# A graph layer on one core: the same 4 x 1 MB ring of adj as 4 x 2 MB, split in groups of two chunks in place of four

**Profile.** The page is one execution under the profiler, slowest core; times in us unless marked ns, Lnnn a source line. Parts: engine busy times, 40 slices in busy tenths (PEclk is TensorE's granted clock), DMA queues, the critical chain, the costliest instruction groups (busy, mean ns, idle before and its releaser), DMA issues.

```text
span 782.8 us, 10406 instructions
## 1 busy us (share of the span) xinstructions
PE 732.9 (94%) x3200; PEld 586.6 (75%) x3200; DVE 647.3 (83%) x591; ACT 553.1 (71%) x430; POOL 0.2 (0%) x4
## 2 busy tenths in 40 slices
PE   4889999899999999999999999999999999999995
PEld 3668777677778888778677788877778677786774
DVE  4977877878799888878878898888878888879795
ACT  5776767667687776767768686776777667767674
POOL 0000000000000000000000000000000000000000
PEclk9999999999999999999999999999999999999999
DMA  9999999999999999999999999999999999999991
GB/s 353 411 373 373 338 349 360 332 353 355 358 399 360 391 369 364 355 365 345 353 365 340 374 410 350 367 352 388 336 358 347 363 344 360 384 347 354 371 331 64
DMA packets 41883, 277.08 MB, mean 354 GB/s; under 512 B 4624, under 2 KB 4752, under 8 KB 9360
## 3 DMA queue, kind: packets, MB, share of 16 engines
q1 hardware_dynamic: 39424, 272.91, 92.4%
q10 hardware_dynamic: 2448, 4.03, 1.4%
HBM read 272.73 MB, written 4.19 MB: 354 GB/s over the span
## 4 chain that ended last, share of the span: by engine, by line
DMA 46%; DVE 21%; ACT 15%; PE 11%; issue 5%; SPq 1%; ACTq 0%; DVEq 0%
DMA adj_raw<-adj_groups 46%; DVE adj_low L346 19%; ACT adj_high L224 14%; PE y_acc L492 11%; DVE rows L371 1%; SPq L174 0%; ACT rows L282 0%; DVE stats L380 0%; ACTq L238 0%; DVEq L343 0%; PE agg L463 0%; DVE x_low L360 0%; DVE factor L415 0%; DVE square L409 0%; DVE rstd L418 0%
## 5 line engine op out<-in xcount | busy, mean ns | idle before, releaser
L346 DVE TENSOR_TENSOR adj_low<-adj_raw,adj_high 128x2048 fp32r<-128x2048 f32 (+1 forms) x261 | 583.5, 2250 | 117.6 <-ACT adj_high L224 116.2
L224 ACT ACTIVATE adj_high<-adj_raw 128x2048 fp32r<-128x2048 f32 (+1 forms) x261 | 491.2, 1886 | 198.9 <-DMA adj_raw<-adj_groups 178.3
L492 PE MATMUL y_acc<-adj_high,x_high 128*128 128x512 f32 x1024 | 408.7, 399 | 41.7 <-DVE adj_low L346 41.0
L492 PE MATMUL y_acc<-adj_low,x_high 128*128 128x512 f32 x1024 | 400.4, 391 | 0.0
L492 PE MATMUL y_acc<-adj_high,x_low 128*128 128x512 f32 x1024 | 400.0, 391 | 0.0
L492 PEld LDWEIGHTS y_acc<-adj_high,x_high 128*128 128x128 f32 x1024 | 192.7, 188 | 107.7 <-DVE adj_low L346 58.4
L492 PEld LDWEIGHTS y_acc<-adj_high,x_low 128*128 128x128 f32 x1024 | 192.8, 188 | 41.3
L492 PEld LDWEIGHTS y_acc<-adj_low,x_high 128*128 128x128 f32 x1024 | 192.9, 188 | 37.2
L282 ACT ACTIVATE rows<-rows,shift,rstd 128x128 f32<-128x128 f32 x62 | 25.6, 483 | 15.7 <-DVE shift L421 15.7
L371 DVE SCALAR_TENSOR_TENSOR rows<-x_all,keep,rows 128x128 f32<-128x128 f32 x64 | 18.1, 346 | 4.9 <-ACT rows L270 4.9
L463 PEld LDWEIGHTS agg<-weights,y_t 128*128 128x128 f32 x128 | 16.6, 191 | 2.2 <-issue 1.0
(11 more groups left out here) (19 smaller groups left out, 26.2 us busy)
## 6 DMA issues: line engine op xcount, KB each, us to landing
adj_raw<-adj_groups SPq DMA_DIRECT2D x254, 1024.0 KB, 7.1
out_rows<-rows ACTq DMA_DIRECT2D x15, 256.0 KB, 6.8
x_all<-x_rows SPq DMA_DIRECT2D x3, 1024.0 KB, 10.6
adj_raw<-adj_groups SPq DMA_DIRECT2D x4, 512.0 KB, 6.2
x_all<-x_rows SPq DMA_DIRECT2D x2, 512.0 KB, 5.6
out_rows<-rows SPq DMA_DIRECT2D x1, 256.0 KB, 2.0
weights<-w_agg ACTq DMA_DIRECT2D x1, 64.0 KB, 4.0
gate_logits<-gate_w ACTq DMA_DIRECT2D x1, 32.0 KB, 2.9
```

The lines of the kernel that those rows point to most:

```text
L224: nc.scalar.activation(adj_high[:, slot, part], adj_raw[:, slot, part], ACT.Copy)\
L346: nc.vector.tensor_tensor(adj_low[:, slot, part], adj_raw[:, slot, part], adj_high[:, slot, part].bitcast(F32), ALU.subtract)\
L492: last = nc.tensor.matmul(y_acc[:, parity, :], x_part[:, chunk, :], adj_part[:, g % RING, part], start=(chunk == 0 and n == 0), stop=(chun ...
```

**Old kernel.**

| | before |
|---|---|
| time, median of 3 | 791.86 us (782.53 to 798.61) |
| span of the profiled execution | 782.8 us |
| PE busy (matmul) | 732.9 us, 94% |
| DVE busy | 647.3 us, 83% |
| ACT busy | 553.1 us, 71% |
| q1, the loads of adj and x | 272.91 MB, 92.4% of 16 engines |
| HBM read and written | 272.73 MB and 4.19 MB, mean 354 GB/s |
| chain that ended last | DMA 46%, DVE 21%, ACT 15%, PE 11%, issue 5% |

**Task.**

```python
def _L0_gnn_ref(X, A_hat, w, W_agg):
    agg = jnp.matmul(jnp.matmul(A_hat, X), W_agg)      # 8192x8192 @ 8192x128 @ 128x128
    agg = jax.nn.relu(agg)
    s = jax.nn.sigmoid(w)[:, None]
    return s * agg + (1.0 - s) * X

x = _layernorm(x + _L0_gnn_ref(x, adj, L0_gnn_w, L0_gnn_W_agg), axis=-1)   # float32 throughout
```

**Patch.** The raw ring of adj stays at four slots, but a slot now holds eight chunks (2 MB, 16 KB in each partition) and is filled by one DMA. ScalarE and VectorE split it in four groups of two chunks, each an instruction of 128x1024, and the rings of adj_high and adj_low keep four slots of such a group: eight chunks instead of sixteen. A raw slot is loaded again when its fourth group is split. The SBUF used is the same in sum. x is loaded and split in eight pieces of eight chunks, one ahead of each load of adj of the first block, instead of in five loads and six splits of growing size; the very first split of x is of two chunks as before. The steps of the previous block stand at the same chunks of the stream, but for ROOT, INVERT, NORMALIZE and STORE, which stand within four chunks of where they were. The first load has a first piece of two chunks and the last load a last piece of two chunks. On the host adj is laid out in loads of 2 MB.

```diff
-GROUP_CHUNKS = 4
+GROUP_CHUNKS = 2
 GROUP = GROUP_CHUNKS * BLOCK
 GROUPS = CHUNKS // GROUP_CHUNKS
 RING = 4
 ROUNDS = GROUPS // RING
...
-X_LOADS = [(0, 8, 0), (8, 16, 1), (16, 32, 3), (32, 48, 6), (48, 64, 9)]
-X_SPLITS = [(0, 2, 0), (2, 8, 1), (8, 16, 2), (16, 32, 3), (32, 48, 6), (48, 64, 10)]
...
+LOAD_GROUPS = 4
+LOAD_CHUNKS = LOAD_GROUPS * GROUP_CHUNKS
+LOAD = LOAD_CHUNKS * BLOCK
+LOADS = CHUNKS // LOAD_CHUNKS
+SLOTS = 4
...
+X_CHUNKS = 8
+X_FIRST = 2
+X_GROUPS = X_CHUNKS // GROUP_CHUNKS
+X_AHEAD_OF = X_GROUPS // LOAD_GROUPS
...
-COPY_AT = RING
-PRODUCT_AT = RING
-GATE_AT = 2 * RING
-MIX_AT = 2 * RING + 1
-STATS_AT = 2 * RING + 2
-ROOT_AT = 3 * RING
-INVERT_AT = 3 * RING + 1
-NORMALIZE_AT = 3 * RING + 2
-STORE_AT = 3 * RING + 3
+COPY_AT = 8
+PRODUCT_AT = 8
+GATE_AT = 16
+MIX_AT = 18
+STATS_AT = 20
+ROOT_AT = 24
+INVERT_AT = 26
+NORMALIZE_AT = 28
+STORE_AT = 30
...
-        adj_raw = sbuf("adj_raw", [P, RING, GROUP])
+        adj_raw = sbuf("adj_raw", [P, SLOTS, LOAD])
         adj_high = sbuf("adj_high", [P, RING, GROUP], F32R)
         adj_low = sbuf("adj_low", [P, RING, GROUP], F32R)
...
             def free_slot(round_, slot):
-                sp.wait_ge(low_ready, ROUND_CHUNKS * (round_ - 1) + GROUP_CHUNKS * (slot + 1))
-            def load_group(round_, slot):
-                sp.dma_start(adj_raw[:, slot, :], adj_groups[round_ * RING + slot])\
+                sp.wait_ge(low_ready, LOAD_CHUNKS * (SLOTS * (round_ - 1) + slot + 1))
+            def load(round_, slot):
+                sp.dma_start(adj_raw[:, slot, :], adj_loads[round_ * SLOTS + slot])\
                   .then_inc(adj_landed[slot], 16)
...
+            for n in range(LOADS):
+                if n % X_AHEAD_OF == 0:
+                    load_x(n // X_AHEAD_OF)
+                if n == 0:
+                    load_pieces(0, 0, EDGE * BLOCK, first_piece_landed)
                     continue
...
# ScalarE
+                    act.wait_ge(group_used, RING * (b * ROUNDS + g // RING - 1) + g % RING + 1)
+                nc.scalar.activation(adj_high[:, g % RING, :],
+                                     adj_raw[:, slot, part_of * GROUP:(part_of + 1) * GROUP],
+                                     ACT.Copy).then_inc(high_ready, GROUP_CHUNKS)
...
# VectorE
+            def split_group(b, g):
+                dve.wait_ge(high_ready, CHUNKS * b + GROUP_CHUNKS * (g + 1))
+                n, part_of = divmod(g, LOAD_GROUPS)
+                nc.vector.tensor_tensor(
+                    adj_low[:, g % RING, :],
+                    adj_raw[:, n % SLOTS, part_of * GROUP:(part_of + 1) * GROUP],
+                    adj_high[:, g % RING, :].bitcast(F32), ALU.subtract)\
+                  .then_inc(low_ready, GROUP_CHUNKS)
...
# TensorE
-                    if c % EDGE == 0:
-                        pe.wait_ge(low_ready, CHUNKS * b + chunk + EDGE)
+                    if c == 0:
+                        pe.wait_ge(low_ready, CHUNKS * b + chunk + GROUP_CHUNKS)
```

More of the change, by code:

```diff
@@ L50, with build @@
 ROUNDS = GROUPS // RING
-ROUND_CHUNKS = RING * GROUP_CHUNKS
 EDGE = 2
-assert BLOCKS % 2 == 0 and GROUPS % RING == 0
-X_LOADS = [(0, 8, 0), (8, 16, 1), (16, 32, 3), (32, 48, 6), (48, 64, 9)]
-X_SPLITS = [(0, 2, 0), (2, 8, 1), (8, 16, 2), (16, 32, 3), (32, 48, 6), (48, 64, 10)]
-COPY_AT = RING
-PRODUCT_AT = RING
-GATE_AT = 2 * RING
-MIX_AT = 2 * RING + 1
-STATS_AT = 2 * RING + 2
-ROOT_AT = 3 * RING
-INVERT_AT = 3 * RING + 1
-NORMALIZE_AT = 3 * RING + 2
-STORE_AT = 3 * RING + 3
[L74 to L83, removed]
+LOAD_GROUPS = 4
[3 more added lines that the diff above has]
+SLOTS = 4
+SLOT_ROUNDS = LOADS // SLOTS
+assert BLOCKS % 2 == 0 and GROUPS % RING == 0 and LOADS % SLOTS == 0
+X_CHUNKS = 8
+X_PIECES = CHUNKS // X_CHUNKS
+X_FIRST = 2
[10 more added lines that the diff above has]
+STORE_AT = 30
+def build(nc, adj_loads, x_rows, gate_w, w_agg, out_rows):
     with ExitStack() as ctx:
@@ L128, in build @@
         agg = psum("agg", [P, TILES, BLOCK])
-        adj_landed = [semaphore(f"adj_landed{s}") for s in range(RING)]
+        adj_landed = [semaphore(f"adj_landed{s}") for s in range(SLOTS)]
         first_piece_landed = semaphore("first_piece_landed")
         last_piece_landed = semaphore("last_piece_landed")
-        x_landed = [semaphore(f"x_landed{n}") for n in range(len(X_LOADS))]
+        x_landed = [semaphore(f"x_landed{s}") for s in range(X_PIECES)]
         weights_landed = semaphore("weights_landed")
@@ L169, in free_slot, with load_pieces @@
             def free_slot(round_, slot):
-                sp.wait_ge(low_ready, ROUND_CHUNKS * (round_ - 1) + GROUP_CHUNKS * (slot + 1))
-            def load_group(round_, slot):
-                sp.dma_start(adj_raw[:, slot, :], adj_groups[round_ * RING + slot])\
+                sp.wait_ge(low_ready, LOAD_CHUNKS * (SLOTS * (round_ - 1) + slot + 1))
+            def load(round_, slot):
+                sp.dma_start(adj_raw[:, slot, :], adj_loads[round_ * SLOTS + slot])\
                   .then_inc(adj_landed[slot], 16)
-            def load_pieces(group, slot, first_landed):
-                cut = EDGE * BLOCK
-                sp.dma_start(adj_raw[:, slot, 0:cut], adj_groups[group, :, 0:cut])\
+            def load_pieces(round_, slot, cut, first_landed):
+                n = round_ * SLOTS + slot
+                sp.dma_start(adj_raw[:, slot, 0:cut], adj_loads[n, :, 0:cut])\
@@ L182, in load_pieces @@
                   .then_inc(first_landed, 16)
-                sp.dma_start(adj_raw[:, slot, cut:GROUP], adj_groups[group, :, cut:GROUP])\
+                sp.dma_start(adj_raw[:, slot, cut:LOAD], adj_loads[n, :, cut:LOAD])\
                   .then_inc(adj_landed[slot], 16)
[L186 to L194, removed]
-                    continue
-                if g >= RING:
-                    free_slot(g // RING, g % RING)
-                load_group(g // RING, g % RING)
@@ L199, in _, with load_x @@
-            end = BLOCKS * ROUNDS - 1
-            with sp.Fori(ROUNDS, end) as r:
-                for s in range(RING):
+            def load_x(n):
+                c0, c1 = n * X_CHUNKS, (n + 1) * X_CHUNKS
+                sp.dma_start(
+                    x_all[:, c0:c1, :].rearrange("p (b t) d -> p b (t d)", t=TILES),
+                    x_rows[c0 // TILES:c1 // TILES].rearrange("b p n -> p b n"))\
+                  .then_inc(x_landed[n], 16)
+            for n in range(LOADS):
[3 more added lines that the diff above has]
+                    load_pieces(0, 0, EDGE * BLOCK, first_piece_landed)
+                    continue
+                if n >= SLOTS:
+                    free_slot(n // SLOTS, n % SLOTS)
+                load(n // SLOTS, n % SLOTS)
@@ L202, in _ @@
+            end = BLOCKS * SLOT_ROUNDS - 1
+            with sp.Fori(SLOT_ROUNDS, end) as r:
+                for s in range(SLOTS):
                     free_slot(r, s)
-                    load_group(r, s)
-            for s in range(RING - 1):
+                    load(r, s)
+            for s in range(SLOTS - 1):
                 free_slot(end, s)
-                load_group(end, s)
-            free_slot(end, RING - 1)
-            load_pieces(BLOCKS * GROUPS - 1, RING - 1, last_piece_landed)
+                load(end, s)
@@ L212, in _ @@
+            free_slot(end, SLOTS - 1)
+            load_pieces(end, SLOTS - 1, LOAD - EDGE * BLOCK, last_piece_landed)
             sp.wait_ge(normed_ready, BLOCKS)
@@ L220, in _, with split_group @@
         def _(act):
[L221 to L233, removed]
+            def split_group(b, g, has_before, early=None):
+                n, part_of = divmod(g, LOAD_GROUPS)
+                round_ = b * SLOT_ROUNDS + n // SLOTS
+                slot = n % SLOTS
+                if early is not None:
+                    act.wait_ge(early, 16)
                 else:
@@ L236, in split_group, with split_x_high @@
                 if has_before:
[L238 to L249, removed]
+                    act.wait_ge(group_used, RING * (b * ROUNDS + g // RING - 1) + g % RING + 1)
+                nc.scalar.activation(adj_high[:, g % RING, :],
+                                     adj_raw[:, slot, part_of * GROUP:(part_of + 1) * GROUP],
+                                     ACT.Copy).then_inc(high_ready, GROUP_CHUNKS)
+            def split_x_high(n, first=0, end=X_CHUNKS):
+                act.wait_ge(x_landed[n], 16)
+                nc.scalar.activation(x_high[:, n * X_CHUNKS + first:n * X_CHUNKS + end, :],
+                                     x_all[:, n * X_CHUNKS + first:n * X_CHUNKS + end, :], ACT.Copy)\
+                  .then_inc(x_high_ready, end - first)
             def copy_y(b, parity, first, end):
@@ L305, in stream_block @@
                         store(b - 1)
-                    ends = last_block and g >= GROUPS - RING
-                    split_group(b, g, True, in_pieces=ends,
-                                lands=last_piece_landed if ends and g == GROUPS - 1 else None)
```

(50 more changed lines are left out.)

**Predicted.** Stream DMA and TensorE, coupled by the raw ring, were taken to bound the kernel together. A block going from 47.2 to 46 us, booked as 15 x 1.3 = 19.5 us off 791.9, gave 772 us, range 750 to 800.

**Effect.** Faster: a run takes 3.8% less time than it did.

| | before | after |
|---|---|---|
| time, median | 791.11 us of 4 (782.53 to 798.61) | 758.99 us of 4 (758.74 to 759.47) |
| ratio | 1 | 0.962, 95% interval 0.957 to 0.967 |
| span of the profiled execution | 782.8 us | 757.1 us |
| PE / DVE / ACT busy | 732.9 / 647.3 / 553.1 us | 722.2 / 671.6 / 594.5 us |
| chain that ended last, first terms | DMA 46%, DVE 21%, ACT 15%, PE 11% | PE 76%, DVE 11%, ACT 4%, DMA 4% |

What follows compares the result with a forecast made beforehand.

Steps and rivals of the forecast that it cites:

- what lifts the supply: Loads of adj: doubling the bytes that can be under way should lift the DMA share and let loads run ahead.
- The price of the smaller instructions: VectorE's splitting: four chunks take 2444 instead of 2291 ns, 39.1 us a block, booked as added fixed time.
- VectorE level with TensorE: Steady blocks: VectorE needs 44.5 us, as much as TensorE, so some norm bursts reach TensorE; a block taken at 46 us.
- the halved split rings as the way to slower: Gate, mix, norm and inverse: each block loses 2 us, giving 808 us; chance 0.11 of slower by over 2%.
- The size of the sum: Whole kernel: 15 blocks x 1.3 us = 19.5 us less, 791.9 - 19.5 = 772 us.
- slower case: Whole kernel: 48.3 us a block gives 791.9 + 15 x 1.1 = 808 us, slower by 2%; chance 0.11 beyond 2%.
- the start: First block: stays as it is, since it brings the same 20 MB; no gain booked.
- the base: Whole kernel: the time before the change, 791.9 us, from which the 19.5 us gain was taken.
- The DMA share: Steady stream: share of 0.96 at 352 to 375 GB/s, read as DMA bounding the kernel together with TensorE.

**Why the prediction came out on the right side, and where its reason was wrong.**

**Which way, and how far.** The forecast was 772 us, within 750 to 800, faster by 2.5%, with a chance of 0.48 for faster by over 2%. Measured were 758.99 us, faster by 3.8% (ratio 0.962, interval 0.957 to 0.967). The gain was 32 us where 19.5 us were forecast.

**The main cause.** The finer splitting suffices for the whole gain, without a larger ring. Before, a raw slot of 1 MB was loaded in some 7 us, then copied whole by ScalarE (1.93 us), then subtracted whole by VectorE (2.30 us), and only then loaded again. Where nothing else came between, 4.64 us passed from the landing to the next load; the mean turn of a slot was 11.8 us. Four slots at that turn bring a block of adj in 47 us, and TensorE could have done it in about 44 to 45 (its matmuls start 0.228 us apart when they wait for nothing). Split in two pieces of two chunks, VectorE works on the first piece while ScalarE copies the second: 3.86 us are left after the landing where nothing else comes between, and the mean turn is 11.3 us, 45 us a block. The kernel before with this splitting alone, its four slots of 1 MB and all else untouched, took 755.2 us against 792.1 us. With the same splitting, but each slot loaded again only after the next group's first piece was split, the mean turn was 12.1 us and the kernel took 803.1 us, though TensorE got its data in the same small pieces. So the slot's return decides the time. In that run the slot was held longer than in the kernel before (6.1 against 5.1 us after the landing), so a small part for TensorE's earlier data isn't excluded; a kernel with the slot's earlier return in which TensorE waits for whole groups wasn't tried.

**The step whose reason was wrong: what lifts the supply.** The prediction held that doubling the bytes of adj that can be under way lifts the supply, and booked smaller instructions as a cost only (2444 instead of 2291 ns of VectorE for four chunks). The supply did rise as it said: 423 GB/s between 50 and 100 us, and ScalarE, which had waited 144.6 us for loads between 100 and 700 us, waited for none. But the bytes were not needed. With finer splitting and the 4 MB of raw ring of before, the kernel took 753.3 us; the change, with 8 MB, took 759.0 us. The price of the smaller instructions was right (1222 ns each, and as they overlap a little 607.7 us busy for 512 of them), but VectorE wasn't level with TensorE: it was busy for 41.4 us of a block of 45.6 us (545.13 of 600 us), where 44.5 us with its waits were reckoned. What the prediction didn't do was to follow a slot from landing to its next load. The chain of waits of the kernel before showed it: a whole instruction of ScalarE and a whole one of VectorE in series. That the time still fell within the range, on the forecast side, was in part luck: the splitting that was booked as a cost suffices for the gain that was put down to the ring. The larger ring with whole groups of four chunks split at a time wasn't run, so what the ring would give by itself stays open.

**What the doubled raw ring does.** It pays back part of what the halved split rings cost. With split rings (adj_high and adj_low) of eight chunks, the raw ring of eight slots of 1 MB took 756.8 us and that of four slots 764.1 us: 7.2 us, against 26 us that were gained over the 790.1 us of the kernel before without it. The halved split rings cost 10.8 us (764.1 against 753.3 us). Larger DMAs bring nothing that shows: 2 MB each took 759.0 us and 1 MB each 756.8 us, at 423 and 421 GB/s while the ring was filled. Those two times weren't taken side by side, so that the 2 us between them aren't settled.

**VectorE level with TensorE, and the halved split rings as the way to slower.** The prediction priced this at about 2 us a block if it went badly and took about 1.5 us (46 less the floor of 44.5) as likely. A block took 45.6 us, 1.1 us over that floor. The halved rings' part was 0.7 us a block (10.8 us in all), and it lies where it was expected: TensorE has a gap of 0.84 us once a block, when VectorE does the mix and the moments.

**The size of the sum.** The sum took 1.3 us a block off, where its own figures (47.2 less 46) give 1.2: 18 us and 774 us, not 19.5 and 772. (Its slower case has a like slip: 2 us more than 46 are 48.0, not 48.3.) Two terms were off. A block took 45.6 us (2632 matmuls in 600 us), not 46, and against the 47.1 us of before the 15 blocks gave 23 us; of the other 2.6 us between the profiled spans most lies at the start, which had been taken as unchanged: the first product with W_agg begins at 74.3 us instead of 76.0. The other term is the base. The rate of before was read from an execution with a span of 782.8 us, at the fast end of its times, and the gain was taken off the median of 791.9 us. The medians lie 32.1 us apart and the profiled spans 25.7 us: 6.4 us of the gain are in that choice. The executions of before spread over 782.5 to 798.6 us, those of after over 758.7 to 759.5 us. It fits a chain that ran through the loads (46% of it before, 4% after), so that each uneven load shows in the time, but no run tests this: the kernel before with only the finer splitting has 54% in loads and spreads over 752.8 to 757.3 us.

**The DMA share.** The prediction read a share of 0.96 at 352 to 375 GB/s as DMA being at its bound together with TensorE. Between 300 and 400 us of the kernel after the share is 0.96 as well, at 374 GB/s, while ScalarE waits for no load between 100 and 700 us. The share didn't show the limit; the wait at the landing did.

**What to carry to other kernels.**

Where a ring of buffers feeds a chain of engines, write down the turn of one slot: load, each instruction that must end before the slot comes free, and the wait for the next load. Pieces that let the second engine start before the first has ended take time out of that turn at no cost in memory, as long as the smaller instructions' fixed time falls on engines with room (here VectorE, busy for 91% of the steady stretch). Try this before buying a larger ring with memory taken from another one: here the larger ring gave 7.2 us and the smaller neighbour cost 10.8 us.

**What the runs showed of the hardware that was not expected.**

The time from issue to landing of a 1 MB load goes with how many are under way. From the mean landing time and the rate of issue, an estimate is 2.5 loads under way with the finer splitting, 2.3 in the kernel before and 2.0 with the slots freed late; the mean landing times are 7.0, 6.7 and 6.0 us. So a longer hold is partly given back by shorter loads: 1.0 us more of hold than in the kernel before (6.1 against 5.1 us) made the turn only 0.3 us longer and the time 11 us.

The busy share of the DMA engines hardly tells 352 from 420 GB/s: 0.96 at 352 to 375 GB/s before the change, 0.96 at 374 and 375 GB/s after it, 1.01 at 421 to 423 GB/s. It fell where the supply did, to 0.90 at 335 GB/s with the slots freed late and to 0.80 at 296 GB/s with two slots of 2 MB.
